# A new order of the work inside each step of a software-pipelined decoder block

### Which function is being tuned?

```python
def layernorm(x): return (x - mean(x)) / sqrt(var(x) + 1e-5)

# 1. linear attention; phi(v) = elu(v) + 1, q and k rotated by position (rope)
q, k, v = heads(layernorm(x) @ Wq.T), heads(layernorm(x) @ Wk.T), heads(layernorm(x) @ Wv.T)
q, k = phi(rope(q)), phi(rope(k))
num = cumulative_sum_over_time(k * v) . q         # causal
den = max(cumulative_sum_over_time(k) . q, 1e-6)
x = x + (num / den) @ Wo.T
# 2. cross-attention; the context is key and value, without projections
s = heads(layernorm(x)) . heads(ctx) / sqrt(8)
s = where(mask == 0, -1e9, s)
x = x + softmax(s) . heads(ctx)
# 3. mixture of experts
xf = layernorm(x)
xn = layernorm(xf) * ln_scale + ln_bias
probs = softmax(xn @ gate_w.T)
w = top2(probs) / (sum(top2) + 1e-5)
out = (silu(xf @ sWg) * (xf @ sWu)) @ sWd            # shared expert
for e in range(8):
    out += w[:, e] * ((silu(xf @ Wg[e]) * (xf @ Wu[e])) @ Wd[e])
x = x + out
```

### What does the change do?

No operation, size, buffer or engine is changed. On each of the four engines the loop in `step` becomes a flat list of calls, in another order. `a_k_T` gets two waits that `a_q_T` already had, since the keys are now turned before the queries. On TensorE, for example, `b_values` of a pair comes later, `a_k_T` comes before `c_norm_T` and `a_q_T`, and `c_logits` before the last `a_values`. On VectorE `c_weights` precedes the divisions and `a_feature`, and `b_shift` of the fourth pair follows `a_feature` and `a_statistics`. On ScalarE each `b_exp` and mask has a new place. On GpSimd the first `c_scatter` of a group precedes `a_block(f, 0)` and `a_block(f, 1)`.

The diff is below; the removed loops, which the kernel above shows, and ScalarE's shared-expert calls are left out.

```diff
@@ -521,6 +521,8 @@
                 turned_T(FRONT1, 0).then_inc(S["a_qT_ps"], 1)
 
             def a_k_T(f, h, d):
+                pe.wait_ge(S["a_r1"], f + 1)
+                pe.wait_ge(S["a_r2"], 2 * f + 2)
                 if on(d):
                     pe.wait_ge(S["c_read"], d + 1)
                 elif on(h):
@@ -744,43 +746,68 @@
             def step(s, par):
                 f, a, h, b, c, d = s + 1, s, s - 1, s - 2, s - 3, s - BEHIND
                 odd = 1 - par
...
+                if on(b - 1):
+                    b_values(b - 1, 2, odd)
+                scores(a, b, 0, par)
+                if on(h):
+                    b_ctx_T(h, a)
+                shared(s, 0)
+                if on(f):
+                    a_norm_T(f, d)
+                if on(b - 1):
+                    b_probs_T(b - 1, 3, a, 0)
+                shared(s, 1)
+                if on(f):
+                    a_project(f, h)
+                if on(b - 1):
+                    b_values(b - 1, 3, odd)
+                scores(a, b, 1, par)
+                if on(h):
+                    a_out_T(h, f, d)
+                if on(f):
+                    a_project_v(f)
+                if on(b):
+                    b_probs_T(b, 0, a, 1)
+                if on(a):
+                    a_values(a, 0, par)
+                if s_is_last(s) and on(d):
+                    c_positions(d, h)
+                if on(h):
+                    a_out(h, f)
+                shared(s, 2)
+                scores(a, b, 2, par)
+                shared(s, 3)
+                if on(a):
+                    a_values(a, 1, par)
+                if not s_is_last(s) and on(d):
+                    c_positions(d, h)
+                if on(f):
+                    a_k_T(f, h, d)
+                shared(s, 4)
+                if on(c):
+                    c_norm_T(c, h, odd)
+                if on(b):
+                    b_probs_T(b, 1, a, 2)
+                if on(f):
+                    a_q_T(f, h, c)
+                if on(b):
+                    b_values(b, 0, par)
+                shared(s, 5)
+                shared(s, 6)
+                if on(b):
+                    b_values(b, 1, par)
+                scores(a, b, 3, par)
+                if on(a):
+                    a_values(a, 2, par)
+                if on(b):
+                    b_probs_T(b, 2, a, 3)
+                if on(c):
+                    c_logits(c, f, d)
+                if on(a):
+                    a_values(a, 3, par)
+                shared(s, 7)
+                if on(h):
+                    b_norm_T(h, f)
 
             def shared(s, k):
 
@@ -999,44 +1026,90 @@
             def step(s, par):
                 e, f, a, h, b, c, d = s + 2, s + 1, s, s - 1, s - 2, s - 3, s - BEHIND
                 odd = 1 - par
...
+                if on(a):
+                    a_mask(a, 0)
+                if on(f):
+                    a_norm_evac(f)
...
+                if on(b - 1):
+                    b_probs_evac(b - 1, 3)
+                if on(f):
+                    a_qk_evac(f)
+                if on(b):
+                    b_exp(b, 0)
...
+                if on(h):
+                    b_context(h, odd, 0)
...
+                if on(a):
+                    a_mask(a, 1)
+                if on(h):
+                    a_out_evac(h)
...
+                if on(f):
+                    a_v_evac(f, odd)
...
+                if on(b):
+                    b_probs_evac(b, 0)
+                if on(h):
+                    b_context(h, odd, 1)
...
+                if on(b):
+                    b_exp(b, 1)
+                if on(c):
+                    c_norm(c, odd)
+                if on(a):
+                    a_mask(a, 2)
+                if on(e):
+                    a_norm(e)
...
+                if on(c):
+                    c_norm_evac(c, odd)
...
+                if on(b):
+                    b_probs_evac(b, 1)
+                if on(f):
+                    a_exp(f)
+                if on(b):
+                    b_exp(b, 2)
...
+                if on(a):
+                    a_mask(a, 3)
+                if on(c):
+                    c_second_row(c, odd)
+                if on(h):
+                    b_norm(h)
...
+                if on(b):
+                    b_probs_evac(b, 2)
+                if on(h):
+                    b_norm_evac(h, odd)
+                if on(b):
+                    b_exp(b, 3)
+                if on(c):
+                    c_exp(c)
 
             steps(step)
 
@@ -1185,40 +1258,54 @@
             def step(s, par):
                 e, f, a, h, b, c, d = s + 2, s + 1, s, s - 1, s - 2, s - 3, s - BEHIND
                 odd = 1 - par
...
+                if on(d - 1) and (not s_is_last(s - 1)):
+                    c_scatter(d - 1, odd, 2)
+                if on(e) and (not s_before(s, -1)):
+                    rsqrt(e, a_mv, a_rs, a_nm, S['a_ag'], S['a_pw'], S['a_rsd'], S['a_xnd'])
+                if on(a):
+                    a_block(a, 2, par)
+                if s_is_last(s):
+                    for n in range(0, 3):
+                        split_weights(n)
+                if on(d - 1) and (not s_is_last(s - 1)):
+                    c_scatter(d - 1, odd, 3)
+                if on(b):
+                    b_block(b, 3, par)
+                if s_is_last(s):
+                    for t in range(GT):
+                        c_scatter(d, par, t)
+                if on(h):
+                    b_block(h, 0, odd)
+                if on(f):
+                    a_rope(f)
+                if on(h):
+                    b_block(h, 1, odd)
+                if on(c):
+                    rsqrt(c, c_mv, c_rs, c_nm, S['c_ag'], S['c_pw'], S['c_rsd'], S['c_xf'])
+                if on(a):
+                    a_block(a, 3, par)
+                if on(h):
+                    b_bias(h, odd)
+                    b_block(h, 2, odd)
+                if on(c):
+                    c_variance(c)
+                if s_is_last(s):
+                    for n in range(3, 6):
+                        split_weights(n)
+                if on(h):
+                    rsqrt(h, b_mv, b_rs, b_nm, S['b_ag'], S['b_pw'], S['b_rsd'], S['b_xnd'])
+                if not s_is_last(s) and on(d):
+                    c_scatter(d, par, 0)
+                if isinstance(s, int) and s == GROUPS:
+                    split_shared_weights()
+                if on(f):
+                    a_block(f, 0, odd)
+                    a_block(f, 1, odd)
+                if not s_is_last(s) and on(d):
+                    c_scatter(d, par, 1)
+                if s_is_last(s):
+                    for n in range(6, 8):
+                        split_weights(n)
 
             pool.wait_ge(S["set_z"], SET_ZERO - 1)
             rsqrt(0, a_mv, a_rs, a_nm, S["a_ag"], S["a_pw"], S["a_rsd"], S["a_xnd"])
@@ -1508,53 +1595,108 @@
             def step(s, par):
                 e, f, a, h, b, c, d = s + 2, s + 1, s, s - 1, s - 2, s - 3, s - BEHIND
                 odd = 1 - par
...
+                if s_is_last(s) and on(d):
+                    c_first(d)
+                if not s_is_last(s) and on(d):
+                    c_first(d)
+                if shared_of(s, 0) + 1 in range(GROUPS):
+                    s_low(shared_of(s, 0) + 1)
+                if shared_of(s, 0) in range(GROUPS):
+                    s_hidden(shared_of(s, 0))
+                if shared_of(s, 0) in range(1, GROUPS + 1):
+                    s_add(shared_of(s, 0) - 1)
+                if s_is_last(s) and on(d):
+                    c_second(d)
+                if on(h):
+                    a_divide(h, 1)
+                if shared_of(s, 1) + 1 in range(GROUPS):
+                    s_low(shared_of(s, 1) + 1)
+                if on(h):
+                    b_context(h, odd)
+                if shared_of(s, 1) in range(GROUPS):
+                    s_hidden(shared_of(s, 1))
+                if on(b):
+                    b_shift(b, 0)
+                if shared_of(s, 2) + 1 in range(GROUPS):
+                    s_low(shared_of(s, 2) + 1)
+                if on(c):
+                    b_divide(c, 1)
+                if s_is_last(s) and on(d):
+                    c_weights(d, par)
+                if on(c):
+                    c_statistics(c)
+                if shared_of(s, 1) in range(1, GROUPS + 1):
+                    s_add(shared_of(s, 1) - 1)
+                if on(b):
+                    b_shift(b, 1)
+                if shared_of(s, 2) in range(GROUPS):
+                    s_hidden(shared_of(s, 2))
+                if not s_is_last(s) and on(d):
+                    c_second(d)
+                if on(f):
+                    a_rotate(f)
+                if s_is_last(s) and on(d):
+                    c_index(d, par)
+                if s_is_last(s):
+                    tiles_per_expert()
+                if shared_of(s, 2) in range(1, GROUPS + 1):
+                    s_add(shared_of(s, 2) - 1)
```

(56 more changed lines are left out.)

### Where does the old version spend its time?

The page is one execution under the profiler, slowest core; times in us unless marked ns, Lnnn a source line. Parts: engine busy times, 40 slices in busy tenths (PEclk is TensorE's granted clock), DMA queues, the critical chain, the costliest instruction groups (busy, mean ns, idle before and its releaser), DMA issues.

```text
span 927.4 us, 36954 instructions
## 1 busy us (share of the span) xinstructions
PE 768.7 (83%) x14483; PEld 616.7 (66%) x14483; DVE 655.4 (71%) x1784; ACT 589.9 (64%) x1185; POOL 601.0 (65%) x761
## 2 busy tenths in 40 slices
PE   4678888787887787887887767699889999999990
PEld 3456666666665665665665545588768998998870
DVE  2247788787686868786868777677957777778873
ACT  3568888768677777776777655545226666666650
POOL 5476656776876967966966857424916666666652
PEclk9899999898898998898899987699999999999995
DMA  9311102202202122112022210500123332336776
GB/s 244 69 49 48 35 18 60 61 26 57 62 27 53 34 56 54 37 56 54 29 63 54 56 39 20 160 10 24 44 56 88 89 89 87 92 92 176 211 202 174
DMA packets 95751, 68.48 MB, mean 74 GB/s; under 512 B 9392, under 2 KB 87739, under 8 KB 95584
## 3 DMA queue, kind: packets, MB, share of 16 engines
q1 hardware_dynamic: 84304, 47.88, 19.7%
q0 software_dynamic: 8640, 16.93, 5.3%
q10 hardware_dynamic: 2640, 1.31, 0.5%
HBM read 42.99 MB, written 24.02 MB: 72 GB/s over the span
## 4 chain that ended last, share of the span: by engine, by line
PE 42%; POOL 21%; DVE 14%; issue 12%; ACT 8%; DMA 1%; SPq 1%; POOLq 0%; ACTq 0%; DVEq 0%
POOL routed L1163 7%; PE pair_x L820 7%; PE bank L838 7%; POOL Qblk L1120 4%; PE pair_y L820 4%; POOL phi L1148 3%; PE bank L740 3%; PE pair_x L652 2%; POOL Kblk L1120 2%; PE pair_x L728 2%; PE pair_y L728 2%; PE bank L806 2%; DVE Ex L1334 2%; DVE mx L1330 2%; PE pair_y L828 2%
## 5 line engine op out<-in xcount | busy, mean ns | idle before, releaser
L1241 POOL DMA_INDIRECT mixed<-f_y,f_x x142 | 139.2, 980 | 95.6 <-issue 63.5
L1163 POOL DMA_INDIRECT routed<-c_row,c_idx x128 | 132.7, 1037 | 41.0 <-issue 41.0
L652 PE MATMUL pair_x<-con,Ex 128*128 128x128 f32 x512 | 79.6, 306 | 37.5 <-ACT Am L923 33.0
L1120 POOL TENSOR_TENSOR Qblk<-qT,con 128x512 f32<-128x512 f32 x64 | 67.0, 1053 | 51.2 <-DVE qT L1290 50.9
L838 PEld LDWEIGHTS bank<-Qblk,Am 128*128 128x128 f32 x568 | 82.2, 190 | 18.9 <-issue 9.1
L652 PEld LDWEIGHTS pair_x<-con,Ex 128*128 128x128 f32 x512 | 65.2, 158 | 43.9 <-issue 38.8
L838 PE MATMUL bank<-Qblk,Am 128*128 x568 | 88.3, 278 | 1.0 <-issue 0.5
L952 ACT ACTIVATE Ex<-Ex 128x1024 f32<-128x1024 f32 x64 | 67.3, 1051 | 21.1 <-DVE Ex L1334 21.1
L1330 DVE TENSOR_REDUCE mx<-pair_y 128x16 f32<-128x1024 f32 x64 | 77.2, 1207 | 4.3 <-PE pair_y L563 3.8
L563 PE MATMUL pair_y<-Kblk,KQ 32*64 32x256 f32 x1024 | 80.0, 432 | 0.0
L1334 DVE TENSOR_TENSOR Ex<-pair_y,mx 128x1024 f32<-128x1024 f32 x64 | 78.4, 1224 | 2.2
(11 more groups left out here) (210 smaller groups left out, 2186.6 us busy)
## 6 DMA issues: line engine op xcount, KB each, us to landing
f_x<-routed SPq DMA_DIRECT2D x142, 65.0 KB, 1.8
ctxD<-in_ctx SPq DMA_DIRECT2D x32, 256.0 KB, 4.1
ctxP<-in_ctx SPq DMA_DIRECT2D x16, 256.0 KB, 2.9
maskB<-in_mask_BxS_if SPq DMA_DIRECT2D x16, 256.0 KB, 4.4
Cblk<-mixed SPq DMA_DIRECT2D x16, 256.0 KB
Kblk<-mixed SPq DMA_DIRECT2D x16, 256.0 KB
block_out<-X SPq DMA_DIRECT2D x11, 256.0 KB
mixed<-f_y,f_x POOLq DMA_INDIRECT x142, 2.4
```

Of the source, the lines that this page charges most:

```text
L652: ins = pe.transpose(banks[s][:, rp * P:(rp + 1) * P], Ex[:, j % 2, rp // 2, s, rp % 2 * 2:rp % 2 * 2 + 2, :] .rearrange("p r n -> p (r n) ...
L1120: return pool.tensor_tensor(dst[:, j, :, :, :], both.to_broadcast([P, 2, RH, T]), rows, ALU.mult)
L1163: pool.indirect_dma_start(routed[:, :], bass.IndirectOffsetOnAxis(ap=c_idx[:, par, t, n:n + 1], axis=0), c_row[:, par, t, n, :], None, bou ...
L1241: pool.indirect_dma_start(mixed[:, :], bass.IndirectOffsetOnAxis(ap=f_x[:, u, D + 1:D + 2].bitcast(I32), axis=0), f_y[:, u, :], None, boun ...
```

### What were the times without the change?

| quantity | before |
|---|---|
| time, median of 3 | 931.46 us |
| time of the profiled execution | 929.33 us |
| its span | 927.4 us |
| TensorE (PE) busy | 768.7 us, 83% |
| VectorE (DVE) busy | 655.4 us, 71% |
| ScalarE (ACT) busy | 589.9 us, 64% |
| GpSimd (POOL) busy | 601.0 us, 65% |
| mean granted TensorE clock | 0.924 of full |

### What was expected?

It took TensorE's path through a ring of waiting queues as the step: 26.7 + 3.3 + 0.8 = 30.8, say 31.2 us. 931.5 - 32 (steps) + 4 (shared-expert stage) = 903.5; predicted 904 us, range 882 to 932.

### What happened to the run time?

New time over old: 0.952, so faster.

The kernel after took 887.58 us (median of 10 runs, 885.23 to 891.62) against 932.3 us of the kernel before on the same chips (10 runs, 929.17 to 936.22): a ratio of 0.952, 95% interval 0.950 to 0.955. The profiled execution took 880.85 us, its span is 879.0 us; it is faster than each of the ten timed ones, so the readings of its trace are those of its fastest execution.

What follows compares the result with a forecast made beforehand.

Steps and rivals of the forecast that it cites:

- the ring of in-order queues: In the steady steps no engine is full; in-order queues wait for each other, a step taking 33.1 us.
- GpSimd's waits at 5.2 us a step: In the steps before, GpSimd waits 5.2 us each, for the rotated queries and the routing weights; an order can change it.
- the earlier weights: VectorE makes routing weights before the divisions and features, so GpSimd issues one pair of scatters while it would have waited.
- length of a step after: A step of the new kernel: 26.7 + 3.3 + 0.8 = 30.8, say 31.2 us.
- 26.7 us busy: TensorE's busy time in a step, scaled from one 50 us stretch.
- 3.3 idle: TensorE idle per step: key turn 0.9, logits 0.5, evictions a few tenths, first scores about 1; put at about 3.3 us.
- 0.8 for hops between engines: An allowance of 0.8 us in each step for hops from engine to engine.
- the saving of 1.9 us a step: Each full step falls from 33.1 to 31.2 us, 32 us saved in all.
- 17 were assumed: The saving of 1.9 us was counted over some 17 full steps.
- TensorE's 5.8 us of waits a step: TensorE waits for the mask's eviction, shifted scores and third norm, 5.8 us a step, which an order can change.
- The loss of 4 us in the shared-expert stage: Several units make low parts only after the unit before is multiplied out, with TensorE already busy 49.7 of 50 us.
- The way it could have come out slower: GpSimd's later norm factors and the key turn's new wait add 1 us a step: about 950 us; slower by over 1%: 0.12.

### Why the prediction held, and where its reasons were off

The prediction was 904 us with a range of 882 to 932 us; 887.6 us was measured, so the direction held and the gain was 45 us where 28 were forecast.

**The main cause.** Two of the many moves made the gain, and they belong together: VectorE makes a group's routing weights ahead of the rotated features, and GpSimd issues the first pair of that group's scatters ahead of the first query block. With these two moves alone in the kernel before it took 877.9 us instead of 932.1; with these two undone in the kernel after it took 933.4 us. GpSimd's own queue in a full step is 30 us of work and issue gaps. Before the change it also waited 5.5 us a step for VectorE: first for the rotated queries, then for the weights. After it, it waits 1.2 us. A full step went from 35.46 to 31.20 us, and the ten full steps with the one behind them account for 47.5 of the 48.4 us that the profiled span lost.

**The ring before.** In every full step of the kernel before, the chain of work that ended last went from GpSimd's scatters and norm factors over ScalarE and TensorE to ScalarE's exponentials, then over VectorE's features and weights (4.2 us together), and back to the scatters. The moves take the weights and the scatters out from behind the exponentials.

**What the undone moves do not show.** In the kernel after with the two moves undone the step was as long as before, but for another reason in part: one small comparison on VectorE (128x32) took 3.9 us on average where it takes 0.2 us in the kernel after, and it lay on the chain that ended last while GpSimd did not from 169 to 403 us. The mechanism rests on the kernels that start from the one before.

**How the two halves work.** VectorE stood idle 3.6 us a step, waiting for the exponentials behind which the features are made. The weights need nothing of them, and their nine small instructions (1.8 us) fit in that idle time, so they cost VectorE little and come earlier. That half alone gave 895.7 us and took away the wait for the weights. The wait for the queries (2.6 us a step) stayed. With the weights ready, the first two scatters (1.0 us each and a gap of 0.3) fill that wait; that is the way from 895.7 to 877.9 us. The order matters: the scatters' move alone made the kernel slower (940.6 us), since GpSimd then stood 6.1 us a step in one wait for the weights with the query block behind it.

**What the prediction had right.** It named the ring of in-order queues, put GpSimd's waits at 5.2 us a step, and named the earlier weights and the scatters that now stand where GpSimd waited for the queries.

**A right number by luck.** Its length of a step after, 31.2 us, is the measured one, but it was added up on the wrong engine and from a wrong scale. It took TensorE as the path: 26.7 us busy, 3.3 idle and 0.8 for hops between engines, 30.8, rounded up to 31.2. The 26.7 was scaled to a step of 33.1 us; in the full steps TensorE was busy 28.9 us before and 27.1 after. The idle parts that it names come to 2.4 us and a few tenths, not 3.3, and no run shows them or the hops. What stood in their place is GpSimd's queue, 30.0 us, with 1.2 us of waits.

**The terms that were mis-sized.** The prediction divided the time between the first and the last start of the once-a-step copy by 15 and took 33.1 us for a step before. That mean has the four short steps at the start in it, in which the later stages do not run yet: 111 us for four. A full step was 35.46 us. So the saving of 1.9 us a step was really 4.3 us. The number of steps erred the other way: 17 were assumed, but only the ten steps at 4.26 us and the one behind them, at 4.9 us, gained. 32 us were forecast for the steps, and 47.5 came. The two errors partly hid each other, which is luck too.

**TensorE's share of the argument.** The prediction also gave weight to TensorE's 5.8 us of waits a step and its new list. With the old lists of TensorE and ScalarE and only the two moves, TensorE's waits for other engines shrank from 43 to 31 us in 240, and the kernel took 877.9 us. With the full change they shrank further, to 14 us, and it took 887.6 us. So fewer waits of TensorE bought nothing by themselves. The clock rose as well: from 200 to 440 us the granted TensorE clock rose from 0.90 to 0.96, that is a larger share of time at 2.4 GHz and less at 1.2, and a matmul's busy time there fell from 36.6 to 34.4 ns (busy time divided by count). It rose in the kernel with the two moves alone as well (to 1.00), whose TensorE list was never touched, so the rise followed from the moves. How much of the gain came by way of it was not separated. The low clock was not what made the step long: from 297 to 333 us of the kernel before it was 0.95, and the step there took 35.4 us.

**The loss of 4 us in the shared-expert stage**, which the prediction put down to units that make their low parts later, did not show against the kernel before: what follows the last start of the copy is 376.3 us and was 376.6. Against the kernel with the two moves alone it is 4.8 us longer (371.5 us there). Those are single profiled executions, the one of the kernel after is faster than its timed ones, and no run put back that stage's order by itself. The term stays open.

**The way it could have come out slower** was that GpSimd, the fullest queue, makes the norm factors behind more work and, with the new wait of the key turn, adds 1 us a step. GpSimd's queue did become the limit over much of the steps: in the trace of the kernel after the chain that ended last is GpSimd's alone from 210 to 355 us, and taking 1.94 us of mask bias a step off GpSimd saved 16 to 19 us in the kernel after and 6 us in the kernel before. But that queue is 30 us long, and the step before was 35.5.

**What is left open.** The full change is 10 us slower than the two moves alone (887.6 against 877.9 us). The profiled spans differ by only 2.7 us (879.0 and 876.3), since the profiled execution of the kernel after, 880.85 us, was its fastest (the timed ones took 885 to 892), so some 7 of the 10 us lie in no trace. The steps are irregular in it, 26 to 33 us by the starts of the copy behind the fifth, where those of the two moves alone were 31.2 us each but for the last two. Which of the other moves costs it was not tried. Nor was it tried what the new lists would give with the two moves undone and without the long comparison on VectorE.

The Trainium skill, in DMA: Bandwidth & Descriptors, section SWDGE vs HWDGE vs iDMA, says that for a transfer issued from GpSimd a program on a GpSimd core works out the descriptors. The trace agrees in this: each of the 128 scatters holds GpSimd 1014 ns, and the eight of a step, with their gaps of 0.3 us, are over 10 of its 30 us. In Perfetto Trace Analysis, section Optimization Strategies, the Trainium skill says to optimize whatever engines block the critical path while TensorE idles. The runs agree that what held TensorE up was the work of other engines, VectorE and GpSimd; what they add is that no instruction had to be quicker, since moving two calls took 54 us off.

### To carry to other kernels

In a ring of in-order queues, follow the chain that ended last round one full step, and find the engine whose own queue, without its waits, comes nearest to the step. Read for each of its waits which instruction ends it and what that one stood behind on its own engine. An instruction of another chain that needs nothing from the awaited result belongs ahead of the wait, but only when its own input is early enough: move the producer first, then the consumer. Take the length of a step from full steps alone, and count those. When a move is undone to test a cause, read the chain of that kernel too: here the time came back, but partly on another path.

### What did the runs show that was not expected?

Two calls moved gave 54 us, more than the new order of all four engines (45 us). GpSimd's list alone, which looks like the fix since it fills a wait, cost 9 us without its producer's move. In the six kernels with all their work GpSimd's queue without its waits was 29.8 to 30.1 us in a full step whatever the order, so by an estimate from these rows no order of the same calls brings a step under 30 us. And a comparison of 128x32 values on VectorE, 0.19 us in most places, took up to 4.47 us where it began beside a row of operations on GpSimd.
